# A decoder layer's last two attentions run side by side: each round projects the heads of two rounds later, not of the next

## The diff under test

In round c of batches 2 and 3 the pair projected is c + 4 in place of c + 3, and four pairs in place of three are projected ahead of the rounds: for batch 2 the fourth stands after the choice of experts of batch 1 and before the first norm of batch 3, for batch 3 it stands behind its third pair. All steps stay, each done once; the order, the bank that some steps use and the semaphore waits that follow from them change.

```diff
 def rounds3(b):
     return [((k_(b, ("s3", c), ("e3", c)) if c < NC3 else []) + (k_(b, ("pt3", c - 1)) if 0 < c <= NC3 else []),
-             (k_(b, ("p3", c + 3)) if c + 3 < NP3 else []) + (k_(b, ("pv3", c - 1)) if 0 < c <= NC3 else [])) for c in range(NC3 + 1)]
+             (k_(b, ("p3", c + 4)) if c + 4 < NP3 else []) + (k_(b, ("pv3", c - 1)) if 0 < c <= NC3 else [])) for c in range(NC3 + 1)]
 def last_two():
-    start = [([], k_(3, "t1")), (k_(3, ("v3", 0), ("v3", 1)), k_(3, ("p3", 0), ("p3", 1), ("p3", 2)))]
+    start = [([], k_(3, "t1")), (k_(3, ("v3", 0), ("v3", 1)), k_(3, ("p3", 0), ("p3", 1), ("p3", 2), ("p3", 3)))]
 def whole_order():
-    order += ... + k_(1, "t2") + k_(2, ("p3", 2)) + k_(1, "lg", "choose")
+    order += ... + k_(1, "t2") + k_(2, ("p3", 2)) + k_(1, "lg", "choose") + k_(2, ("p3", 3))
     order += k_(3, "n1", "n1 scale")
     return order + last_two()
```

More of the change, by code:

```diff
@@ L205, in whole_order @@
     order += k_(1, ("wo3", 1)) + f_(3, "wo") + k_(2, ("v3", 0)) + f_(3, "a2t") + k_(1, ("wo3", 2)) + k_(2, ("v3", 1)) + f_(3, "x1t")
-    order += k_(1, ("wo3", 3)) + k_(2, ("p3", 0)) + f_(3, "xm") + k_(1, "n2") + k_(2, ("p3", 1)) + k_(1, "t2") + k_(2, ("p3", 2)) + k_(1, "lg", "choose")
+    order += k_(1, ("wo3", 3)) + k_(2, ("p3", 0)) + f_(3, "xm") + k_(1, "n2") + k_(2, ("p3", 1)) + k_(1, "t2") + k_(2, ("p3", 2)) + k_(1, "lg", "choose") + k_(2, ("p3", 3))
     order += k_(3, "n1", "n1 scale")
```

## The program it belongs to

```python
def attention(x, wq, wk, wv, wo):
    q = (x @ wq).reshape(b, s, H, HD)            # H = 16, HD = 128, s = 256
    k = (x @ wk).reshape(b, s, KV, HD)           # KV = 4
    v = (x @ wv).reshape(b, s, KV, HD)
    q = apply_rope(q, cos, sin)
    k = apply_rope(k, cos, sin)
    k = jnp.repeat(k, rep, axis=2)
    v = jnp.repeat(v, rep, axis=2)
    scores = jnp.einsum('bqhd,bkhd->bhqk', q, k) / np.sqrt(HD)
    scores = jnp.where(causal[None, None], scores, jnp.finfo(scores.dtype).min)
    probs = jax.nn.softmax(scores, axis=-1)
    out = jnp.einsum('bhqk,bkhd->bqhd', probs, v).reshape(b, s, H * HD)
    return out @ wo
...
attn_out = attention(rmsnorm(hidden_states, norm1_w), wq, wk, wv, wo)
h = hidden_states + attn_out
out = h + moe(rmsnorm(h, norm2_w), gate_w, w1, w3, w2)
```

## The kernel as it stood

| | |
|---|---|
| median of 3 runs | 923.95 us (921.38 to 926.27) |
| the profiled execution | 922.22 us, span 920.5 us |
| TensorE busy | 737.9 us, 80% |
| VectorE busy | 443.7 us, 48% |
| ScalarE busy | 320.2 us, 35% |
| GpSimd busy | 270.1 us, 29% |
| TensorE granted clock, mean | 0.894 |
| one sine product of a pair, GpSimd (L1729) | 1275 ns on average, 30 of them |
| one sum of a pair, GpSimd (L1733) | 1297 ns on average, 30 of them |

### Its profile

One profiled execution on the slowest core, in us unless ns is written; L12 is line 12 of the kernel. 1 busy time (PEld: TensorE's weight loads), 2 busy tenths in 40 slices (PEclk: granted clock), 3 DMA queues, 4 the chain that ended last, 5 costly groups with the idle time before them and its releaser, 6 DMA issues.

```text
span 920.5 us, 12096 instructions
## 1 busy us (share of the span) xinstructions
PE 737.9 (80%) x4431; PEld 473.7 (51%) x4431; DVE 443.7 (48%) x1020; ACT 320.2 (35%) x672; POOL 270.1 (29%) x280
## 2 busy tenths in 40 slices
PE   3769888985877999787899966988897659999940
PEld 1524333354533557645455655777786526666620
DVE  5597665547674346687543433544533232222115
ACT  1275434523314663212566211546430012222210
POOL 5130000027322234117533133456523041111034
PEclk8899899996888999988899986899997869999985
DMA  9500003200000000000000014000043211111023
GB/s 309 176 15 2 8 3 140 92 2 23 6 3 1 3 2 1 12 1 26 1 4 2 1 64 141 24 1 1 1 136 120 110 64 46 46 45 42 23 63 97
DMA packets 33081, 42.70 MB, mean 46 GB/s; under 512 B 3872, under 2 KB 26016, under 8 KB 32768
## 3 DMA queue, kind: packets, MB, share of 16 engines
q1 hardware_dynamic: 30240, 34.36, 11.1%
q0 software_dynamic: 2640, 7.21, 2.5%
q10 hardware_dynamic: 144, 0.36, 0.1%
HBM read 26.98 MB, written 14.55 MB: 45 GB/s over the span
## 4 chain that ended last, share of the span: by engine, by line
PE 58%; DVE 19%; POOL 9%; ACT 7%; issue 5%; DMA 2%; POOLq 0%; DVEq 0%; SPq 0%; ACTq 0%
PE psS L1038 9%; DVE negmX L1140 5%; PE psK L1056 4%; PE psK L958 3%; PE psK L904 3%; PE psA L811 3%; PE psS L760 2%; PE psS L705 2%; PE psS L958 2%; ACT P3Y L1613 2%; PE psS L757 2%; PE psK L941 2%; POOL yg L1771 2%; PE psA L958 2%; PE psS L799 1%
## 5 line engine op out<-in xcount | busy, mean ns | idle before, releaser
L1038 PE MATMUL psS<-ew,xeT 128*128 x184 | 84.3, 602 | 0.6 <-issue 0.6
L1140 DVE TENSOR_REDUCE negmX<-psS 128x4 f32<-128x1024 f32 (+1 forms) x62 | 73.6, 1217 | 9.5 <-PE psS L760 8.9
L1538 ACT ACTIVATE PTX<-psS 128x1024 f32<-128x1024 f32 x66 | 65.9, 1042 | 25.2 <-PE psS L786 24.3
L1729 POOL TENSOR_TENSOR rbY<-rbY,rope3s 128x512 f32<-128x512 f32 x30 | 38.2, 1275 | 93.7 <-ACT rbY L1601 93.7
L1461 DVE TENSOR_TENSOR hid<-sil,psS 128x512 f32<-128x512 f32 x23 | 15.8, 687 | 101.3 <-PE psS L1038 96.4
L1737 POOL TENSOR_TENSOR rc3Y<-sm3Y,neg 128x4 f32<-128x4 f32 x24 | 24.3, 1014 | 129.8 <-ACT P3Y L1613 129.8
L1038 PEld LDWEIGHTS psS<-ew,xeT 128*128 128x128 f32 x184 | 35.4, 194 | 35.9 <-issue 34.9
L1613 ACT ACTIVATE P3Y<-psK,mx3Y 128x128 f32<-128x128 f32 x76 | 31.0, 420 | 53.8 <-DVE mx3Y L1310 53.8
L904 PE MATMUL psK<-nTY,wq 128*128 128x256 f32 x168 | 49.4, 447 | 0.0
L1717 POOL TENSOR_TENSOR rstd<-var,neghalf 128x2 f32<-128x2 f32 x8 | 5.6, 706 | 142.9 <-DVE var L1208 142.7
L1763 POOL DMA_INDIRECT xg<-xs_dram,gidx x23 | 21.8, 949 | 82.1 <-PE psA L1025 78.7
(11 more groups left out here) (449 smaller groups left out, 1700.1 us busy)
## 6 DMA issues: line engine op xcount, KB each, us to landing
ew<-in_e SPq DMA_DIRECT2D x24, 512.0 KB, 7.2
xs_dram<-zrow SPq DMA_DIRECT2D x1, 8192.0 KB, 26.5
y_dram<-ysb SPq DMA_DIRECT2D x23, 128.0 KB, 1.7
wq<-in_w3q SPq DMA_DIRECT2D x1, 2048.0 KB, 10.2
wo<-in_w3o SPq DMA_DIRECT2D x1, 2048.0 KB, 8.2
out<-acc SPq DMA_DIRECT2D x8, 128.0 KB, 1.8
xTsX<-in_xT SPq DMA_DIRECT2D x3, 256.0 KB, 2.7
xsX<-in_x SPq DMA_DIRECT2D x3, 256.0 KB, 2.6
```

Of the source, the lines that this page charges most:

```text
L1038: last = mm(psS[:, i % 2, lo // 2:lo // 2 + F], xeT[:, i % 2, k * P:(k + 1) * P], w[:, lo + k * F:lo + (k + 1) * F], start=(k == 0), stop= ...
L1140: empty(v.tensor_reduce(fr(b).negm[:, half, t, :, s, j:j + pairs], two(banks.of(name)).rearrange("p (a j k) -> p a j k", a=2, j=pairs), AX ...
L1538: empty(a_.activation(F.PT[:, (3 * g + c) % PTN, :], two(banks.of(name)), ACT.Exp, scale=HD1 ** -0.5), name)
L1729: p_.tensor_tensor(S.rb[:, i], S.rb[:, i], rope3s[:, 1, :].unsqueeze(1).broadcast_to([P, 2, T]), ALU.mult)\
```

## On the chip

Change in run time: -0.91%.

| | before | after |
|---|---|---|
| median | 922.66 us (920.31 to 926.27, 4 runs) | 912.51 us (911.80 to 913.04, 4 runs) |
| profiled execution; its span | 922.22 us; 920.5 us | 913.04 us; 911.3 us |
| TensorE busy | 737.9 us | 730.6 us |
| VectorE / ScalarE / GpSimd busy | 443.7 / 320.2 / 270.1 us | 444.4 / 319.6 / 270.3 us |

The ratio is 0.9909, with a 95% interval of 0.9884 to 0.9934: faster by 0.7 to 1.2%. VectorE, ScalarE and GpSimd are as busy as before.

The account below looks back on a forecast made before the run. The prediction took TensorE's waits for rotated heads to bound the rounds, then the loop of VectorE and ScalarE. Its terms, -6 - 1.5 + 2 - 1.5 = -7 us, went with a likeliest time of 917.0 us, range 911.0 to 922.5 us.

Parts of the forecast that it names:

- TensorE's 20.7 us of waits for rotated heads go: Before the scores of batches 2 and 3, TensorE's 20.7 us of waits for GpSimd's and VectorE's sums should nearly all go.
- the loop of VectorE and ScalarE takes over at about 12.4 us a round: Once TensorE is early, the loop ScalarE, VectorE, ScalarE sets the round, at about 12.4 us in place of 13.65 us.
- Five rounds give 1.25 us each, 6 us: In each of five rounds of batches 2 and 3, 1.25 us less, 6 us in all.
- The wait of 6.1 us in round 1 gives 1.5 us: TensorE's longest wait for GpSimd's sums, in round 1: 1.5 us counted, as the moved pair precedes batch 3's norm.
- The fourth pair of batch 3 costs 2 us ahead of round 2: Batch 3's fourth pair puts some 2 us more VectorE work ahead of the maxima of round 2.
- The last rounds return 1.5 us: The last rounds, now without a pair to project, return 1.5 us.
- Sum -7 us: All terms together, -6 - 1.5 + 2 - 1.5 = -7 us, all of it reaching the kernel's end.
- The way to slower: VectorE and ScalarE already set every round: Rounds do not shorten, first maxima come about 4 us later, nothing returns it: 928 us; slower by over 0.5%: 0.10.

## Afterwards

### Why the prediction came out right, and where its terms were off

The main cause: before the change, the scores of a round needed a sum that GpSimd made at the end of its work of the round just gone, so GpSimd's 8.3 us of work and then scores, maxima and exponentials (4.9 to 5.7 us) formed one closed loop. Projecting one round earlier opened it, and a loop of VectorE and ScalarE of 12.2 us took over. The five rounds from the third scores of batch 2 to the eighth went from 69.93 to 61.25 us, or 13.99 to 12.25 us each, and the whole kernel from 922.66 to 912.51 us, ratio 0.9909 (0.9884 to 0.9934).

That it was this batch and this engine was tested. With the change for batch 2 alone the kernel took 911.91 us against 921.17 before (ratio 0.9911). With it for batch 3 alone it took 924.32 us (1.0021, interval 0.9982 to 1.0059). With each of GpSimd's sums of batch 2 made twice, the kernel before took 939.79 us (+18.6 us), the changed one 914.21 us (2.3 us over the batch 2 kernel of the same chip).

The forecast was 917.0 us, range 911.0 to 922.5 us, faster with a chance of 0.62. Point by point:

- **TensorE's 20.7 us of waits for rotated heads go.** They did, all of them; TensorE took on other, shorter waits for ScalarE.
- **They do not all come off the end, because the loop of VectorE and ScalarE takes over at about 12.4 us a round.** Right. It came to 12.23 us in the middle rounds and 12.25 us over five. With 1.2 us of VectorE copies added to every round of batch 3 in the changed kernel the middle rounds took 13.43 us, 1.20 us more, and the whole gain was gone (924.65 us, against 921.33 us for the kernel before on the same chip). Projecting two rounds further ahead than before instead of one gave no shorter rounds (12.60 us over five) and 915.76 us. ScalarE's part is read from the timelines alone.
- **Five rounds give 1.25 us each, 6 us.** This term was mis-sized: they gave 8.7 us. The round time of before was taken as 13.65 us, from four rounds; the first of the five, from scores at 588.89 to scores at 604.24, took 15.35 us, and 12.88 us after, so it gave 2.5 us. The other four gave 1.55 us each, in part because TensorE's clock rose.
- **The wait of 6.1 us in round 1 gives 1.5 us.** It gave 0.7 us. The moved pair delayed batch 3's norm and the first maxima, as argued: the first scores of batch 2 started 3.4 us later, the second ones 0.7 us earlier. In place of 6.1 us TensorE waits 1.9 us for the norm and 1.3 us for a bank that ScalarE holds.
- **The fourth pair of batch 3 costs 2 us ahead of round 2.** From the second to the third scores of batch 2 the changed kernel took 2.5 us more than before (19.38 against 16.91 us), but the pair is only a small part of that, so the size was near by luck: with the change for batch 2 alone, and that pair where it was, the same round took 18.75 us. The pair showed a round later, where that kernel was 2.5 us ahead of the full change (fourth scores 61.71 us behind the first projection of batch 2, against 64.26 us), and by the output projection it had cost nothing (131.50 against 131.26 us).
- **The last rounds return 1.5 us.** They returned 1.7 us.
- **Sum -7 us.** From the first projection of batch 2 to its output projection the same parts measured -8.7 - 0.7 + 2.5 - 1.7 = -8.6 us. The part behind it added 0.4 us and 1.0 us of the span's 9.2 us lay ahead of it, where both kernels do the same work.
- **The way to slower: VectorE and ScalarE already set every round.** Not so: the rounds shortened once GpSimd's sum was taken out of their way, and with that sum made twice the old round grew from 13.65 to 16.87 us. But the second loop was close: at 620.21 us, in every other round, the old maxima started straight behind VectorE's own work, 0.1 us after TensorE had finished what they read. What was right about this rival is the delay of the first maxima by 4.5 us (their second half ended at 569.2 in place of 564.7), or 5.5 us counted from the first projection of batch 2, which the later rounds gave back.

One price was left out of the forecast: TensorE's clock. Over four rounds the granted clock went from 0.94 to 1.00 of 2.4 GHz. Of these rounds before the change two took 14.06 us at a granted clock of 0.88, and two 13.23 us at 1.00. An estimate from them is that 2 x 0.83 = 1.7 us of the 6.2 us gained in the four rounds came with the clock, and 4.5 us from the loop itself (13.23 to 12.1 us a round). It stays an estimate, as no run changed the clock alone.

### What to carry to other kernels

When engines walk through one list in order, follow the loop that leads back to the same engine in the next round, not a single wait: the distance between making and using a value must be one whole round for the longest loop, and more than that bought nothing here (five rounds of 12.60 us on average against 12.25 us) while its start-up costs (3.7 us more from the first projection of batch 2 to its output projection). To see what a removed wait will be worth, look for the engine that comes next with no idle in front of it; the time per round falls to that engine's loop, here 12.2 us from 14.0. Take the old time per round over all rounds that change, the uneven first one too, and look at the clock of each: rounds at full and at half speed are not one number.

### What the runs showed of the hardware

VectorE's operations with two SBUF inputs are lengthened where GpSimd works on SBUF at the same moment. Of the rotation's sum in the changed kernel the shortest took 0.69 us and the longest 1.57 us, and the latter, from 616.31 us, started inside GpSimd's sum of 615.80 to 617.33 us and ended 0.55 us after it. So did VectorE's sine product from 615.18 us, 1.02 us long, which ended 0.54 us after GpSimd's of 614.39 to 615.66 us, and in the kernel before the one from 617.26 us, 1.53 us long, which ended 0.54 us after GpSimd's sum of 616.99 to 618.25 us. GpSimd is lengthened where it starts second: its sum from 615.80 us, begun while VectorE's sine product ran, took 1.53 us, while the one from 616.99 us, begun before VectorE's operation, took 1.26. With the sum made twice GpSimd's second one took 1.71 us. The Trainium skill, "GPSIMD Engine Reference", section "1. Specifications", says that GpSimd's SBUF interfaces are shared with VectorE and that Vector instructions with two SBUF inputs contend for them. The trace agrees: the rotation's product raX, which reads PSUM and SBUF, took 0.68 us at 614.59 us, while GpSimd's sine product ran from 614.39 to 615.66 us. VectorE's sum and sine product together lose 0.9 + 0.3 = 1.2 us a round in this way, inside the loop that sets it now.

TensorE's clock fell behind some short idle times and not behind others. In the kernel before, a wait of 2.5 us came once in two rounds, as at 604.24 us, and about a microsecond later a pair of score matmuls took 1.06 us instead of 0.60; behind waits of 1.7 us, in the rounds between, that did not happen. But in the changed kernel a wait of 2.93 us, at 646.48 us, left the clock at full speed, and with batch 3 alone changed waits of 2.5 us at 621.73 and 634.96 us did too, while one of the same length at 648.19 us had half speed directly behind it. So the length of one idle time did not decide it here. The Trainium skill, "TensorE: Matmul & The Clock Gate", section "What's actually happening", says that "the default state is throttled, and activity releases the throttle". The trace agrees in part: with GpSimd's sum made twice in the kernel before, TensorE idled 3.3 us before the scores of three rounds in a row, ran them at half speed, and had a granted clock of 0.80. But more idle time did not always go with a lower clock: over four rounds TensorE idled 8.4 us at a granted clock of 0.94 in the kernel before, and 10.0 us at 0.97 with batch 3 alone changed.
